# A feed-forward gate by Silu over a whole batch instead of Tanh block by block

## The chip, the cores and the metric

One core of a Trainium2 chip. The metric is the device time of the whole kernel in microseconds; less is better.

## The reference

Four batches of 256 tokens, width 256, all in float32. Two layers, each an attention-like part and a feed-forward part, with gains tanh(g):

```
x = x + tanh(g_xattn[0]) * attention(ctx: softmax(q k^T), applied to layernorm(x))
x = x + tanh(g_ffn[0])   * ffn(layernorm(x))
        # g = (x @ gate_w^T) * gate_s ; u = (x @ up_w^T) * up_s        (704 wide)
        # ffn = ((silu(g) * u) @ down_w^T) * down_s
x = x + tanh(g_xattn[1]) * state-space scan(ctx, z = layernorm(x))     (256 channels, 16 states)
x = x + tanh(g_ffn[1])   * product-key experts(layernorm(x))
```

## The kernel before, in words

Tiles have 128 partitions. The scan needs only the context, so it runs beside the first layer. Its stage is one program written out for each engine: 64 units, each one state of one of two channel halves over two batches (512 columns). Sixteen units go with one batch b of the first layer, and the tables at the head of the file (`GATES`, `MAXES`, `SHARES`, `X1_AT`, `X2_AT`, `TURNED`) say behind which unit each step of batch b or b + 1 stands in ScalarE's and VectorE's programs. Every engine works its program in order; semaphores join them.

A unit g is: ScalarE's `decay` (L574, Exp of 512 columns into one of three PSUM banks), VectorE's `scan` (L841, a TENSOR_TENSOR_SCAN; its other operand `dBu` comes from GpSimd's L392), and then the product with C. For states of even number ("kept") GpSimd makes it for both halves (L399), for the others VectorE does, from PSUM (`times_c`, L853). TensorE adds the products up (`add_y`, `add_kept`, L1169). ScalarE may make the decay of unit g once the bank of unit g - 3 is done with (L574's wait).

The feed-forward part of batch b lies on top. INTER = 704 is NI = 6 blocks of up to 128 rows (the last has 64).

- TensorE: `open_feed` computes blocks 0 and 1 by `gate_up` (L1193: two products, gate and up, 256 columns each, side by side in PSUM bank 6 or 7) and then `project` for the next batch's attention. `gate_up(b, i)` for i >= 2 waits until VectorE has written `hdn` of block i - 2, as it reuses that block's bank. `down_x2` (L1202, 24 matmuls) needs all six blocks of `hdn` and writes bank 6. Between them stand the steps of the next batch's attention (`energy`, `turn_xl`, `turn_att`, `mix`) and the added units. Behind `down_x2` come added units, then `turn_z` (L1074, batches 1 and 2), and `open_feed` of the next batch, which waits for `x2_ready`.
- ScalarE: `gate(b, i)` (L584) behind decay `GATES[b][i]`: th = Tanh(0.5 * gate_s * g) from PSUM.
- VectorE: `hidden(b, i)` behind the same scan: L859 makes ga = (th + 1) * g, L862 hdn = up * (0.5 * gate_s * up_s) * ga. Both read PSUM. `x2` (L868) adds `down_x2`'s result and takes the sums of the norm.
- ScalarE further: `copy_qk` (L465, L466) behind the first gate, `softmax_exp` (L471), `copy_xlT` (L461), `normalise` (L454), `copy_attT` (L476), the norms of x (L448), `save_y` (L590, batch 2 only), and `copy_zT` (L561) behind decay 12 of batches 1 to 3. Behind the last decay comes L633, a Silu over 1536 columns.

In units of a batch, blocks 0 to 5 stood at 1, 2, 4, 5, 7, 8 (batch 0: 3, 4, 5, 6, 8, 9); x1 at 9 (11), x2 at 13 (15; 14 in batch 3). GpSimd's first instructions are memsets; then come the small loads.

## Time and profile before

| what | us |
|---|---|
| median of 3 runs | 383.44 (381.09 to 385.42) |
| the profiled execution | 381.97 |
| its span, first to last instruction | 380.2 |
| VectorE busy | 300.2 (79%) |
| TensorE busy, matmuls | 317.6 (84%) |
| ScalarE busy | 147.0 (39%) |
| GpSimd busy | 141.9 (37%) |
| mean granted clock of TensorE | 0.936 |

The span begins with loads and the convolution (to about 46 us), goes through the scan stage (to about 188 us) and ends with the experts. PE is TensorE's matmuls, PEld its weight loads, DVE VectorE, ACT ScalarE, POOL GpSimd, SP the engine that issues most DMAs. A granted clock of 1.00 is the full 2.4 GHz. The time in brackets behind a row of a timeline is how long the engine had been idle ahead of it, and what ended that. Starts are in us from the span's start.

### The profile page before, as it was taken

To read this page: it belongs to the slowest core of one execution; us is meant where nothing else is said; L and a number is where in the kernel's file an instruction comes from. 1 tells how busy PE (TensorE), PEld (TensorE's weight loads), DVE (VectorE), ACT (ScalarE), POOL (GpSimd) and SP (SyncE) were. 2 spreads that over 40 slices of the span, in tenths; PEclk is the share of its full clock that TensorE was granted. 3 is DMA by queue.
4 is the path that set the end of the run, shared out by engine and by line. 5 is a ranking of instruction groups with operands and counts; after the bars stand their busy time and mean duration, and the time that the engine had idled before them with its cause. 6 is when DMAs were issued, how large, how long until landed. Compare 5 with 4: busy or idle time off the path is not lost.

```text
span 380.2 us, 6288 instructions
## 1 busy us (share of the span) xinstructions
PE 317.6 (84%) x2216; PEld 258.7 (68%) x2216; DVE 300.2 (79%) x767; ACT 147.0 (39%) x269; POOL 141.9 (37%) x114
## 2 busy tenths in 40 slices
PE   5866369979997997698547979789959999999797
PEld 2215247758676975676435877778948889988695
DVE  2988998996988997999973979099939995799621
ACT  1899337446825872554513422014301142113100
POOL 6200698897888887996345000000000000000000
PEclk9976689989998999989958999899989999999999
DMA  7760052463673466321000010102010111002100
GB/s 218 232 172 2 2 192 98 123 208 99 231 231 112 145 209 235 113 84 55 0 2 1 0 43 2 43 1 48 24 43 2 30 39 41 0 0 70 43 2 28
DMA packets 21097, 30.62 MB, mean 81 GB/s; under 512 B 3096, under 2 KB 11376, under 8 KB 20816
## 3 DMA queue, kind: packets, MB, share of 16 engines
q1 hardware_dynamic: 17376, 25.11, 22.0%
q10 hardware_dynamic: 3456, 5.04, 4.0%
q8 instruction: 14, 0.23, 0.3%
q0 software_dynamic: 240, 0.16, 0.2%
q14 instruction: 11, 0.09, 0.1%
HBM read 25.97 MB, written 1.18 MB: 71 GB/s over the span
## 4 chain that ended last, share of the span: by engine, by line
PE 29%; DVE 14%; issue 2%; DMA 2%; SPq 2%; ACT 1%; POOL 1%; DVEq 0%; ACTq 0%; POOLq 0%
PE ps L1314 11%; PE ps L1294 7%; PE ps L1306 6%; PE ps L1281 3%; PE ps L1267 2%; DVE sb_arena L1025 2%; DMA sb_arena<-sb_arena 2%; SPq L330 2%; DVE sb_arena L927 1%; DVE sb_top L939 1%; DVE sb_topi L944 1%; DVE sb_arena L1033 1%; DVE sb_eq L987 1%; DVE sb_eq L982 1%; DVE sb_picked L991 1%
## 5 line engine op out<-in xcount | busy, mean ns | idle before, releaser
L392 POOL TENSOR_TENSOR sb_arena<-sb_du,sb_arena 128x1024 f32<-128x1024 f32 x31 | 73.7, 2391 | 3.1 <-DVE ps L841 1.6
L1314 PE MATMUL ps<-sb_e_up,sb_arena 128*128 128x256 f32 x256 | 57.1, 382 | 1.3 <-DVE sb_arena L927 1.3
L1294 PE MATMUL ps<-sb_arena,sb_e_down 128*128 128x256 f32 x256 | 56.0, 379 | 0.7 <-ACT sb_du L650 0.7
L1314 PEld LDWEIGHTS ps<-sb_e_up,sb_arena 128*128 128x128 f32 x256 | 48.1, 190 | 8.3 <-DVE sb_arena L927 1.5
L1294 PEld LDWEIGHTS ps<-sb_arena,sb_e_down 128*128 128x128 f32 x256 | 48.6, 190 | 7.4 <-ACT sb_du L650 0.9
L574 ACT ACTIVATE ps<-sb_delta,sb_A 128x512 f32<-128x512 f32 x64 | 43.6, 688 | 20.0 <-DVE sb_arena L853 11.7
L399 POOL TENSOR_TENSOR sb_arena<-sb_arena 128x1024 f32<-128x1024 f32 x16 | 37.7, 2359 | 17.0 <-DVE sb_arena L841 16.7
L841 DVE TENSOR_TENSOR_SCAN sb_arena<-ps,sb_arena 128x512 f32<-128x512 f32 x32 | 38.2, 1210 | 4.7 <-ACT ps L574 4.7
L927 DVE TENSOR_TENSOR sb_arena<-sb_arena,ps 128x2048 f32<-128x2048 f32 x8 | 18.3, 2287 | 29.7 <-PE ps L1306 29.7
L841 DVE TENSOR_TENSOR_SCAN ps<-ps,sb_arena 128x512 f32<-128x512 f32 x32 | 38.9, 1217 | 2.9 <-ACT ps L574 2.9
L656 ACT ACTIVATE sb_arena<-ps 128x512 f32<-128x512 f32 x32 | 19.1, 597 | 54.9 <-PE ps L1294 54.9
L1193 PE MATMUL ps<-sb_x2T,sb_gate_w 128*128 128x256 f32 (+1 forms) x96 | 30.1, 443 | 8.5 <-DVE sb_hdn L862 4.6
L1169 PE MATMUL ps<-sb_ident,sb_arena 128*128 128x128 f32 x256 | 32.4, 275 | 4.5 <-DVE sb_arena L853 4.5
L1306 PE MATMUL ps<-sb_arena 128*128 128x64 bf16 x768 | 26.5, 200 | 11.1 <-DMA sb_arena<-sb_arena 8.5
L1169 PEld LDWEIGHTS ps<-sb_ident,sb_arena 128*128 128x128 f32 x256 | 28.3, 140 | 9.0 <-DVE sb_arena L853 6.2
L1306 PEld LDWEIGHTS ps<-sb_arena 128*128 128x128 bf16 x768 | 25.9, 103 | 12.5 <-issue 7.5
L1193 PEld LDWEIGHTS ps<-sb_x2T,sb_gate_w 128*128 128x128 f32 (+1 forms) x96 | 19.0, 211 | 14.9 <-DVE sb_hdn L862 5.8
L1193 PE MATMUL ps<-sb_x2T,sb_up_w 128*128 128x256 f32 (+1 forms) x96 | 28.3, 423 | 0.0
L650 ACT COPY sb_du<-ps 128x512 f32<-128x512 f32 x16 | 8.6, 589 | 44.2 <-PE ps L1267 44.2
L1202 PE MATMUL ps<-sb_down_w,sb_hdn 128*128 128x256 f32 (+1 forms) x96 | 23.8, 393 | 0.9 <-DVE sb_hdn L862 0.9
L1193 PEld LDWEIGHTS ps<-sb_x2T,sb_up_w 128*128 128x128 f32 (+1 forms) x96 | 20.3, 212 | 4.6
L853 DVE TENSOR_TENSOR sb_arena<-ps,sb_arena 128x512 f32<-128x512 f32 x32 | 22.0, 686 | 1.6
(144 smaller groups left out, 475.4 us busy)
## 6 DMA issues: line engine op xcount, KB each, us to landing
sb_arena<-bc_scratch SPq DMA_DIRECT2D x64, 256.0 KB, 3.6
sb_arena<-sb_arena SPq DMA_DIRECT2D x32, 96.0 KB, 2.2
sb_e_down<-e_downT ACTq DMA_DIRECT2D x1, 2048.0 KB, 9.2
sb_e_up<-e_up ACTq DMA_DIRECT2D x1, 2048.0 KB, 12.2
sb_x<-x SPq DMA_DIRECT2D x1, 1024.0 KB, 8.4
out<-sb_delta SPq DMA_DIRECT2D x8, 128.0 KB, 1.7
sb_gate_w<-gate_wT SPq DMA_DIRECT2D x1, 704.0 KB, 7.8
sb_up_w<-up_wT SPq DMA_DIRECT2D x1, 704.0 KB, 9.1
```

The costliest lines, as they stand in the source:

```text
L392: pool.tensor_tensor(dBu[:, slot], du[:, :, half * HT:half * HT + HT], bbc[:, slot, :].unsqueeze(1).to_broadcast([P, NC, HT]), ALU.mult).t ...
L399: pool.tensor_tensor(mine, mine, cbc[:, slot, :].unsqueeze(1).to_broadcast([P, NC, HT]), ALU.mult)\
L574: act.activation(h_ps[:, g % BANKS, :], delta[:, c, half * HT:half * HT + HT], ACT.Exp, scale=A[:, c * DS + state:c * DS + state + 1]).the ...
L841: dve.tensor_tensor_scan(h, h_ps[:, g % BANKS, :], dBu[:, g // NC % STATES, g % NC, :], 0.0, ALU.mult, ALU.add).then_inc(scanned, 1)
L853: dve.tensor_tensor(hc[:, n % SLOTS, :], h_ps[:, g % BANKS, :], cbc[:, state % STATES, :], ALU.mult)\
L927: dve.tensor_tensor(mine, mine, W_ps.rearrange("p j g r -> p r g j"), ALU.mult)\
L1169: last = pe.matmul(yT_ps[:, t // TB, t % TB, c * P:c * P + P], src[:, t * P:t * P + P], ident[:, :], is_transpose=True, start=False, stop= ...
L1193: last = pe.matmul(ps[0:m, 6 + s, n * S:n * S + S], w[:, k, i * P:i * P + m], x2T[:, k, :], start=(k == 0), stop=(k == DK_F - 1))
L1202: last = pe.matmul(down_ps_v[:, t, :], hdn[0:m, i, t * P:t * P + P], down_w[0:m, i, :], start=(i == 0), stop=(i == NI - 1))
L1294: last = pe.matmul(ps[:, 5 + n % 2, r * S:r * S + S], e_down[:, k, row * NK:row * NK + NK], xnT[:, k, :], start=(k == 0), stop=(k == DK_F ...
L1306: last = pe.matmul(W_ps[:, j], Y[:, s, j, :], XW[:, s, q, :, j], start=(q == 0), stop=(q == PARTS - 1))
L1314: last = pe.matmul(out_ps[s], GT[:, r, s * P:s * P + P], e_up[:, r, :], start=(r == 0), stop=(r == ROWS - 1))
```

## The change

ScalarE no longer takes a Tanh of each block. It copies gate and up of each block out of PSUM, scaled by gate_s and up_s, into `hdn` and a new tile `ups`, and signals `gate_copied`; TensorE's reuse of a bank hangs on that. Behind the last block's copies ScalarE runs `feed`: one Silu over blocks 0 to 3 from `hdn` into PSUM banks 6 and 7 (1024 columns), one over blocks 4 and 5 in place in `hdn` (512 columns). VectorE's `hidden` now stands once a batch, behind scan 9 (batch 0: 10): one multiply of blocks 0 to 3, PSUM by `ups` into `hdn`, and one of blocks 4 and 5, SBUF by SBUF. Blocks move to units 1, 2, 4, 5, 6, 7 (batch 0: 3 to 8), and TensorE computes blocks 4 and 5 ahead of the added units 2 and 3, with `turn_xl` between them. The missing rows of the last block are zeroed once by GpSimd. Two small constants go.

```diff
--- before.py
+++ after.py
@@ -29,7 +29,8 @@
 STATES = 4
 SLOTS = 8
 KEPT = 4
-GATES = ((3, 4, 5, 6, 8, 9), (1, 2, 4, 5, 7, 8), (1, 2, 4, 5, 7, 8), (1, 2, 4, 5, 7, 8))
+GATES = ((3, 4, 5, 6, 7, 8), (1, 2, 4, 5, 6, 7), (1, 2, 4, 5, 6, 7), (1, 2, 4, 5, 6, 7))
+FEEDS = (10, 9, 9, 9)
 MAXES = (4, 3, 3)
 SHARES = (7, 6, 6)
 X1_AT = (11, 9, 9)
@@ -62,7 +63,7 @@
         bq, bk = sb("bq", [P, 1]), sb("bk", [P, 1])
         gate_w, up_w = sb("gate_w", [P, DK_F, INTER]), sb("up_w", [P, DK_F, INTER])
         down_w = sb("down_w", [P, NI, D])
-        gate_s, up_s, half_gs, both_s = (sb(n, [P, NI]) for n in ("gate_s", "up_s", "half_gs", "both_s"))
+        gate_s, up_s = sb("gate_s", [P, NI]), sb("up_s", [P, NI])
         down_s, dsg = sb("down_s", [P, D]), sb("dsg", [P, D])
         in_w = sb("in_w", [P, DI])
         conv_w, conv_b = sb("conv_w", [P, NC, DC]), sb("conv_b", [P, NC])
@@ -92,8 +93,7 @@
         neg_max, row_sum, row_inv = sb("neg_max", [P, TB]), sb("row_sum", [P, TB]), sb("row_inv", [P, TB])
         att = sb("att", [P, TB, S])
         attT = sb("attT", [P, TB, S])
-        th = sb("th", [P, 2, S])
-        ga = sb("ga", [P, 2, S])
+        ups = sb("ups", [P, NI, S])
         x2T = sb("x2T", [P, DK_F, S])
         hdn = sb("hdn", [P, NI, S])
 
@@ -152,6 +152,7 @@
         h_ps = ps[:, HB:HB + BANKS, :]
         T_ps = ps[:, 4, :].rearrange("p (k s) -> p k s", k=2)
         mm_ps = ps[:, 5, :].rearrange("p (k s) -> p k s", k=2)
+        silu_ps = ps[:, 6:8, :].rearrange("p b (k s) -> p (b k) s", k=2)
         down_ps_v = ps[:, 6, :].rearrange("p (k s) -> p k s", k=2)
         out_ps = [ps[:, 7, 0:D], ps[:, 4, 0:D]]
         W_ps = ps[:, 0:4, :].rearrange("p b (j g r) -> p (b j) g r", g=GROUPS, r=ROWS)
@@ -165,7 +166,8 @@
         act_step, pool_step = sem("act_step"), sem("pool_step")
         front_step, attn_step, feed_step, keys_step = (sem(n + "_step") for n in ("front", "attn", "feed", "keys"))
         ld_front2, ld_small2, ld_xp = sem("ld_front2"), sem("ld_small2"), sem("ld_xp")
-        ga_scaled, d_ready, top_step = sem("ga_scaled"), sem("d_ready"), sem("top_step")
+        d_ready, top_step = sem("d_ready"), sem("top_step")
+        tail_ready, gate_copied = sem("tail_ready"), sem("gate_copied")
         dsg_ready, down_w_ready = sem("dsg_ready"), sem("down_w_ready")
         dve_passed, pool_passed = sem("dve_passed"), sem("pool_passed")
         mv_ready, veps_ready, rstd_ready, shift_ready = sem("mv_ready"), sem("veps_ready"), sem("rstd_ready"), sem("shift_ready")
@@ -350,6 +352,8 @@
         @block.gpsimd
         def _(pool):
             pool.memset(xpad[:, :, :, 0:DC - 1], 0.0).then_inc(pads_ready, 1)
+            pool.memset(hdn[:, NI - 1, :], 0.0).then_inc(tail_ready, 1)
+            pool.memset(ups[:, NI - 1, :], 0.0).then_inc(tail_ready, 1)
             pool.memset(minus_half[:, :], -0.5).then_inc(pool_step, 1)
             pool.memset(ident[:, :], 0.0).then_inc(pool_step, 1)
             pool.wait_ge(pool_step, 2)
@@ -553,6 +557,7 @@
             for c in range(NC):
                 sp_ln(1, c)
             act.wait_ge(a_ready, 1)
+            act.wait_ge(tail_ready, 2)
             act.wait_ge(spv_ready, NC)
             act.wait_ge(xlT_ready, 1)
 
@@ -578,11 +583,16 @@
 
                 m, s = chunk(i), i % 2
                 act.wait_ge(gu_ps, b * NI + i + 1)
-                if i >= 2:
-
-                    act.wait_ge(hdn_ready, b * NI + i - 1)
-                act.activation(th[0:m, s, :], ps[0:m, 6 + s, 0:S], ACT.Tanh, scale=half_gs[0:m, i:i + 1])\
-                    .then_inc(gate_act, 1)
+                act.activation(hdn[0:m, i, :], ps[0:m, 6 + s, 0:S], ACT.Copy, scale=gate_s[0:m, i:i + 1])\
+                    .then_inc(gate_copied, 1)
+                act.activation(ups[0:m, i, :], ps[0:m, 6 + s, S:2 * S], ACT.Copy, scale=up_s[0:m, i:i + 1])\
+                    .then_inc(gate_copied, 1)
+
+            def feed(b):
+
+                act.wait_ge(gate_copied, (b + 1) * 2 * NI)
+                act.activation(silu_ps, hdn[:, 0:4, :], ACT.Silu).then_inc(gate_act, 1)
+                act.activation(hdn[:, 4:NI, :], hdn[:, 4:NI, :], ACT.Silu).then_inc(gate_act, 1)
 
             def save_y():
                 all_added(act, HB)
@@ -606,6 +616,8 @@
                     for i in range(NI):
                         if now == GATES[b][i]:
                             gate(b, i)
+                    if now == GATES[b][NI - 1]:
+                        feed(b)
                     if now == GATES[b][0] and more:
                         copy_qk(b + 1)
                     if b == HB and now == GATES[b][1]:
@@ -749,9 +761,6 @@
             dve.wait_ge(consts_ready, 1)
             for c in range(NC):
                 dve.tensor_scalar(ident_d[:, c, :], ident[:, :], Dp[:, c:c + 1], None, ALU.mult).then_inc(d_ready, 1)
-            dve.tensor_scalar(half_gs[:, :], gate_s[:, :], 0.5, None, ALU.mult).then_inc(front_step, front.one())
-            dve.wait_ge(front_step, front.now())
-            dve.tensor_tensor(both_s[:, :], half_gs[:, :], up_s[:, :], ALU.mult).then_inc(front_step, front.one())
             dve.wait_ge(gains_ready, 1)
             dve.tensor_scalar(dsg[:, :], down_s[:, :], gains[:, 2:3], None, ALU.mult).then_inc(dsg_ready, 1)
 
@@ -853,14 +862,11 @@
                 dve.tensor_tensor(hc[:, n % SLOTS, :], h_ps[:, g % BANKS, :], cbc[:, state % STATES, :], ALU.mult)\
                    .then_inc(hc_ready, 1)
 
-            def hidden(b, i):
-                m, s = chunk(i), i % 2
-                dve.wait_ge(gate_act, b * NI + i + 1)
-                dve.scalar_tensor_tensor(ga[0:m, s, :], th[0:m, s, :], 1.0, ps[0:m, 6 + s, 0:S], ALU.add, ALU.mult)\
-                   .then_inc(ga_scaled, 1)
-                dve.wait_ge(ga_scaled, b * NI + i + 1)
-                dve.scalar_tensor_tensor(hdn[0:m, i, :], ps[0:m, 6 + s, S:2 * S], both_s[0:m, i:i + 1], ga[0:m, s, :],
-                                         ALU.mult, ALU.mult).then_inc(hdn_ready, 1)
+            def hidden(b):
+                dve.wait_ge(gate_act, b * 2 + 1)
+                dve.tensor_tensor(hdn[:, 0:4, :], silu_ps, ups[:, 0:4, :], ALU.mult).then_inc(hdn_ready, 1)
+                dve.wait_ge(gate_act, b * 2 + 2)
+                dve.tensor_tensor(hdn[:, 4:NI, :], hdn[:, 4:NI, :], ups[:, 4:NI, :], ALU.mult).then_inc(hdn_ready, 1)
 
             def x2(b):
                 feed.begin(b)
@@ -876,9 +882,8 @@
                     sums(front, front_step, TB, NT - TB)
                 for b in range(B):
                     more, now = b < B - 1, g - b * UNITS
-                    for i in range(NI):
-                        if now == GATES[b][i]:
-                            hidden(b, i)
+                    if now == FEEDS[b]:
+                        hidden(b)
                     if more:
                         if now == MAXES[b]:
                             row_max(b + 1)
@@ -1187,7 +1192,7 @@
                 m, s = chunk(i), i % 2
                 if i >= 2:
 
-                    pe.wait_ge(hdn_ready, b * NI + i - 1)
+                    pe.wait_ge(gate_copied, (b * NI + i - 1) * 2)
                 for n, w in enumerate((gate_w, up_w)):
                     for k in range(DK_F):
                         last = pe.matmul(ps[0:m, 6 + s, n * S:n * S + S], w[:, k, i * P:i * P + m], x2T[:, k, :],
@@ -1195,7 +1200,7 @@
                 last.then_inc(gu_ps, 1)
 
             def down_x2(b):
-                pe.wait_ge(hdn_ready, b * NI + NI)
+                pe.wait_ge(hdn_ready, b * 2 + 2)
                 for t in range(TB):
                     for i in range(NI):
                         m = chunk(i)
@@ -1220,13 +1225,13 @@
                     pe.wait_ge(y_saved, HB)
                     start_y(1)
                 gate_up(b, 3)
+                gate_up(b, 4)
+                if more:
+                    turn_xl(b + 1)
+                gate_up(b, 5)
                 add_y(b, 2)
                 add_kept(b, 0)
                 add_y(b, 3)
-                if more:
-                    turn_xl(b + 1)
-                gate_up(b, 4)
-                gate_up(b, 5)
                 add_y(b, 6)
                 add_kept(b, 1)
                 if more:
```

## Rows read from the trace of the kernel before

**Rows 1.** Windows: busy us (instructions) of PE, PEld, DVE, ACT, POOL; clock, DMA.

```profile
46.60:187.90 141.30, 122.27 (x650) 98.19 (x648) 128.63 (x199) 76.31 (x145) 118.72 (x78) 0.95 0.44 144
...
160.40:163.40 3.00, 3.00 (x8) 2.42 (x9) 2.96 (x5) 0.00 (x0) 3.00 (x2) 0.60 0.04 15
```

**Rows 2.** Waits (us, times, longest): stage 46:188, then ACT at 89.1:99.3 and 123.8:135.4.

```profile
ACT sb_th L584 <- PE ps L1193: 16.5, 14, 3.8
...
ACT sb_th L584 <- PE ps L1193: 1.4, 3, 0.7
...
ACT sb_th L584 <- PE ps L1193: 1.9, 1, 1.9
```

**Rows 3.** Timeline of batch 1: start us, us, engine, line, operation.

```profile
81.34 0.67 DVE L868 TENSOR_TENSOR sb_x<-sb_x,ps 128x512 f32<-128x512 f32 x1
...
89.11 0.69 ACT L574 ACTIVATE ps<-sb_delta,sb_A 128x512 f32<-128x512 f32 x1
89.72 0.47 ACT L584 ACTIVATE sb_th<-ps,sb_half_gs 128x256 f32<-128x256 f32 x1
...
99.23 0.68 ACT L574 ACTIVATE ps<-sb_delta,sb_A 128x512 f32<-128x512 f32 x1
...
103.14 1.21 DVE L841 TENSOR_TENSOR_SCAN sb_arena<-ps,sb_arena 128x512 f32<-128x512 f32 x1
...
105.50 5.93 PE L1202 MATMUL ps<-sb_down_w,sb_hdn 128*128 128x256 f32 x24
...
113.85 0.70 ACT L574 ACTIVATE ps<-sb_delta,sb_A 128x512 f32<-128x512 f32 x1
...
114.58 1.22 DVE L841 TENSOR_TENSOR_SCAN sb_arena<-ps,sb_arena 128x512 f32<-128x512 f32 x1 [1.39 <-ACT ps L574]
```

**Rows 4.** Groups of VectorE by line: count, then busy us, mean ns, idle before.

```profile
L853 DVE TENSOR_TENSOR sb_arena<-ps,sb_arena 128x512 f32<-128x512 f32 x32 | 22.0, 686 | 1.6
...
L927 DVE TENSOR_TENSOR sb_arena<-sb_arena,ps 128x2048 f32<-128x2048 f32 x8 | 18.3, 2287 | 29.7 <-PE ps L1306 29.7
...
L862 DVE SCALAR_TENSOR_TENSOR sb_hdn<-ps,sb_both_s,sb_ga 128x256 f32<-128x256 f32 (+1 forms) x24 | 11.6, 483 | 0.8
L859 DVE SCALAR_TENSOR_TENSOR sb_ga<-sb_th,ps 128x256 f32<-128x256 f32 (+1 forms) x24 | 9.6, 398 | 0.0
```

**Rows 5.** Timeline at 43 to 47: VectorE's multiplies of two SBUF tiles, GpSimd's.

```profile
43.29 0.69 DVE L825 TENSOR_TENSOR sb_arena<-sb_du,sb_arena 128x512 f32<-128x512 f32 x1
...
43.90 2.83 DVE L825 TENSOR_TENSOR sb_arena<-sb_du,sb_arena 128x512 f32<-128x512 f32 x1
...
43.33 7.94 POOL L392 TENSOR_TENSOR sb_arena<-sb_du,sb_arena 128x1024 f32<-128x1024 f32 x3 [1.49 <-DVE sb_du L784]
```

**Rows 6.** Timeline of ScalarE at the end of the stage.

```profile
181.30 0.69 ACT L574 ACTIVATE ps<-sb_delta,sb_A 128x512 f32<-128x512 f32 x1 [0.44 <-DVE sb_arena L841]
182.01 1.28 ACT L633 ACT_TABLE_LOAD   x1
183.30 1.48 ACT L633 ACTIVATE sb_u<-sb_u 128x1536 f32<-128x1536 f32 x1
```

**Rows 7.** Timeline of batch 2.

```profile
123.86 0.69 ACT L574 ACTIVATE ps<-sb_delta,sb_A 128x512 f32<-128x512 f32 x1
...
135.30 0.70 ACT L574 ACTIVATE ps<-sb_delta,sb_A 128x512 f32<-128x512 f32 x1
...
141.26 5.93 PE L1202 MATMUL ps<-sb_down_w,sb_hdn 128*128 128x256 f32 x24
```

**Rows 8.** Timeline of batch 0.

```profile
58.39 1.09 ACT L448 ACTIVATE sb_xl<-sb_x,sb_shift,sb_rstd 128x256 f32<-128x256 f32 x2 [5.34 <-POOL sb_shift L375]
...
71.80 0.69 DVE L853 TENSOR_TENSOR sb_arena<-ps,sb_arena 128x512 f32<-128x512 f32 x1
```

**Rows 9.** Timeline of batch 3: TensorE's added units, and the scan behind the last gate work.

```profile
156.38 1.91 PE L1169 MATMUL ps<-sb_ident,sb_arena 128*128 128x128 f32 x16
...
176.23 1.20 DVE L841 TENSOR_TENSOR_SCAN ps<-ps,sb_arena 128x512 f32<-128x512 f32 x1
```

## Prediction, made before the changed kernel was run

> **What bounds the kernel now.** I read the windows by stage first, then the waits inside the stage of the change, then the timeline of one batch engine by engine, then the groups for prices. The change lives in the scan stage, 46.6 to 187.9 us. There VectorE is busy 128.6 of 141.3 us, GpSimd 118.7, TensorE 122.3, ScalarE only 76.3 [rows 1]. The averages hide that each batch has two halves. In units 0 to 8 VectorE is nearly never idle, while ScalarE waits 16.5 us in all for the gate and up products, since TensorE may refill a gate bank only once VectorE has written `hdn` [rows 2]. In units 9 to 13 the chain is TensorE's: `down_x2` (5.93 us) starts at 105.50, behind it come the added units and `turn_z`, then ScalarE's `copy_zT`, and only then its next decay, so scan 13 starts at 114.58 after 1.39 us of waiting [rows 3]. That is 9.08 us from the start of `down_x2` to scan 13; batch 2 repeats it. The next batch's gate products wait for the x2 that follows this scan. So two things move the end: when ScalarE delivers decays 8 and 9, and when `down_x2` starts.
>
> **VectorE's part.** Out: 24 pairs of L859 and L862, 0.398 + 0.483 = 0.88 us each, 5.3 us a batch, 21.2 us in all [rows 4]. In, per batch: a multiply 128x1024 with one PSUM operand and one 128x512 with both operands in SBUF. The first is not in the trace; the same instruction takes 0.686 us at 512 columns and 2.287 at 2048 [rows 4], so 1.22 by the line between them; it blocks the next one for some 1.13. It could hardly lie outside 0.9 to 1.4. The second takes 0.69 alone, but L825 shows the same form at 2.83 us when it starts at 43.90 with a GpSimd multiply (from 43.33) under way, against 0.69 for the one before it; GpSimd's three took 7.94 us [rows 5]. So it waits for the GpSimd multiply in flight, 0 to 2.14 us. GpSimd is busy 118.7 of 141.3 us [rows 1] and multiplies at the moment a kept state is scanned. In batches 1 to 3 hidden stands behind scan 9, which releases a GpSimd multiply; 1.13 us later, when the second multiply comes, some 1.25 us of it are left. In batch 0 it stands behind scan 10, one unit later, and meets the start of the next: 2.1 us. Sum of this lock: 2.1 + 3 x 1.25 = 5.9 us; bounds 0 and 4 x 2.14 = 8.6. On balance VectorE gains 21.2 - 4 x (1.22 + 0.69) - 5.9 = 7.7 us, but only where it is the late one.
>
> **ScalarE's part.** Consecutive instructions overlap by 0.08 to 0.1 us (a decay of 0.69 starts at 89.11, the next instruction at 89.72 [rows 3]), so one Tanh of 0.47 blocks ScalarE for 0.37. It becomes two scaled Copies of the same shape and source; I take the same price for each, bounds 0.3 and 0.5. A block costs 0.74 in place of 0.37. Then `feed`: Silu on 1024 and on 512 columns. L633's Silu takes 1.48 us at 1536 columns and a decay 0.69 at 512 [rows 6], so 1.08 and 0.69, in sequence 1.6 us. Silu and Exp don't share a table here: at the end of the stage a table load of 1.28 us stands between the last decay and the Silu of L633 [rows 6]. The changed kernel goes to Silu and back to the decays' Exp in each batch, eight loads, 8 x 1.29 = 10.3 us. With 0.12 for the last copy to end, one feed holds ScalarE for 0.12 + 1.29 + 1.6 + 1.29 = 4.3 us, in which no decay runs.
> The row shows no pause beside the load itself: the decay ends at 181.99, the load runs from 182.01, the Silu starts at 183.30 [rows 6].
> The Trainium skill (ScalarE: Activation LUTs, What ACT_TABLE_LOAD costs) adds a drain of about 1.38 us to the 1.28 of each switch; by that rule the eight would cost 11 us more. It is kept as a rival below.
>
> **Batch 1, worked through.** Its gate products start when x2 of batch 0 is there (81.34), and the decay behind `copy_qk` starts at 89.11 [rows 3]; nothing ahead of that changes. Decay 8 started 10.12 us later, at 99.23, with 1.4 us of waiting for gate products in between [rows 2, 3]. Gate copies now free the banks, so that waiting goes (-1.4); blocks 1 to 4 cost 0.37 more each (+1.5); block 5 has been moved ahead of decay 8 (+0.74), and feed too (+4.3): 15.2 us, decay 8 starts at 104.3. Scans follow a decay's start by 0.73 (113.85 to 114.58 [rows 3]), so scan 8 starts at 105.0. VectorE would have been there much earlier: scan 8 was at 103.14 [rows 3], less five blocks of 0.88 it could be at 98.7. The bound has changed hands; ScalarE is 6.3 us late, and what VectorE saved before it is worth nothing.
> Behind decay 8 stand the two normalising Copies (0.80; the pair is 0.90 us long less the overlap) and decay 9 (0.61), so scan 9 starts 2.14 us after decay 8 does; hidden begins at 3.28, its first multiply blocks to 4.41, the second ends at 5.1, TensorE sees it at 5.15: `down_x2` starts at 109.45 against 105.50, +4.0 us without the lock. What hangs behind it (9.08 us to scan 13) stays.
>
> **The other batches.** Batch 2: the decay behind `copy_qk` at 123.86, decay 8 at 135.30, so 11.44 us with 1.9 of waiting [rows 2, 7]. After: 11.44 - 1.9 + 1.5 + 0.74 + 4.3 = 16.1, and 1.2 more because ScalarE now reaches block 3 while TensorE still opens the second half's y: 17.3. `down_x2` at 123.86 + 17.3 + 5.15 = 146.3 against 141.26 [rows 7]: +5.0.
> Batch 0: ScalarE's normalising waits for GpSimd until 58.39 as before [rows 8]; decays start again at 59.4. To decay 9 ScalarE needs four decays (2.4), four blocks (3.0), the softmax's Exp and `copy_xlT` (1.4) and feed (4.3): 70.6. With the normalising Copies decay 10 starts at 72.0, scan 10 at 72.75, hidden runs 73.9 to 75.7. VectorE needed 9.54 us from the product behind scan 10 (71.80, [rows 8]) to x2 (81.34); now 75.7 + 9.54 = 85.2: +3.9.
> Batch 3 has no attention beside it. TensorE's add of the last units ends at 158.3 [rows 9], four blocks at 0.86 us a product follow to 165.2, ScalarE is through block 5 at 166.6 and through feed at 170.9; scan 8 at 171.6, scan 9 at 172.75, hidden to 175.7. The scan that stood behind the last gate's work started at 176.23 [rows 9], so x2 comes half a us earlier: -0.5.
> Sum: 3.9 + 4.0 + 5.0 - 0.5 = +12.4 us, and the lock, which stands on this path each time, +5.9.
>
> **TensorE's clock.** While feed runs, TensorE runs dry for 3 to 4 us. From 160.4 to 163.4, right behind a wait for `hdn`, the granted clock was 0.60 [rows 1], mostly the lower of its two levels (1.2 against 2.4 GHz): 3 x 0.40 = 1.2 us lost. Here it would fall on `turn_att`, `mix` and the start of `down_x2`; `mix` has some 1.5 us to spare against a locked multiply, so most is swallowed. I take 0.7 in all; bounds 0 and 4 x 1.2 = 4.8.
>
> **At nothing:** two memsets on GpSimd ahead of its loads (it then idles for many us, and ScalarE's first need of them is long after); two constants less on VectorE; the narrower wait of `down_x2`. Without that cover each is worth at most 0.5 us. The table load ahead of L633 stays. The later stage is a chain that only shifts.
>
> **Sum.** 12.4 + 5.9 + 0.7 = +19.0 us. The profiled execution took 381.97 us (span 380.2), 1.47 under the median of 383.44; 381.97 + 19.0 = 401.0, and by the median it would be 402.4. I say 401.
>
> **Rivals.**
> *VectorE stays the bound (faster).* If the three PSUM banks of decays carried the scans over feed, VectorE would gain its 7.7 us and more where it now waits: 21.2 - 4 x 1.82 - 5.9 = 8 to 14 us, 381.97 - 9 = 373. For it: 128.6 us busy. Against: three decays cover some 4 us of scans, feed takes 4.3 after ScalarE is already behind. It decides if decay 8 starts less than 8.9 us (15.2 - 6.3) after the one behind `copy_qk` in batch 1. Chance 0.06.
> *No measurable change.* Half of the above, or no lock and no loads: 381.97 + 12.4 - 10.3 = 384. Chance 0.05.
> *No reloads in the loop*, the tables of Silu serving Exp: 401.0 - 10.3 = 390.7. Against: a load stands at every such switch in the trace [rows 6]. Chance 0.05.
> *The pipeline empties at each switch*, a pause as long as the load again, 8 x 1.28 = 10.3: 411. Against: the gaps of 0.02 us around the load [rows 6]. Chance 0.05.
> The Trainium skill's page of ScalarE's LUTs has this as the drain; by its figure the time would be 412, and no row here agrees so far.
> The forecast holds the remaining 0.79.
>
> **Range.** Low: the sum without lock and clock is 394.4; I reach to 390.5 to take in the case without reloads. High: 12.4 + 8.6 + 4.8 = 25.8, 407.8, and 1.2 for the schedules worked: 409. What a measurement can tell from no change is about 1%, 3.8 us: faster 0.06, same 0.05, slower 0.89.
>
> **What would show it.** Right: eight more table loads of 1.28 us, on ScalarE in pairs around two Silus; in batches 1 and 2 idle time of VectorE before scans 6 to 9 that ends with a decay, 6 us or so each; waits of ScalarE for L1193 nearly gone; `down_x2` at 4 to 7 us later behind its batch's start; a second multiply of hidden at 1.9 to 2.8 us. Wrong: decay 8 on time with VectorE without idle time; hidden's multiply at 0.69; pauses around the loads; batch 3 slower by as much as the others.

## The result, and the profile after

Slower. The changed kernel took 404.11 us (median of 4 runs, 400.09 to 409.80) against 382.26 for the kernel before in the same session (380.29 to 385.42): a ratio of 1.046, interval 1.033 to 1.059 (two of the four runs, 408.00 and 409.80, ran at a lower mean granted clock, 0.89, and are left out of the ratio, so it is lower than that of the two medians). The profiled execution took 400.22 us with a span of 398.4, 18.2 us more than the span before; the mean granted clock was 0.914 in place of 0.936. The forecast was 401.0, worked out from the profiled execution before.

Busy times come first: the engine totals, then the scan stage by engine, as in [rows 1]. Columns are stretch and length, then busy us of PE, PEld, DVE, ACT and POOL with their instruction counts, granted clock, DMA share and GB/s.

```profile
PE 322.6 (81%) x2216; PEld 263.3 (66%) x2216; DVE 293.9 (74%) x725; ACT 171.8 (43%) x309; POOL 143.6 (36%) x116
```

```profile
46.60:205.90 159.30, 127.85 (x637) 102.28 (x635) 120.63 (x156) 100.47 (x183) 118.86 (x76) 0.88 0.40 127
```

The stage is 18 us longer. VectorE does 8.0 us less in it (120.6 against 128.6), so the work the change meant to take off VectorE did go. ScalarE does 24.2 us more and is still the least busy of the four: no sum of busy time shows what the kernel now waits for. The waits of the same stretch do (engine, what waits, for what: us in total, times, longest):

```profile
POOL sb_arena L403 <- DVE sb_arena L850: 31.8, 11, 6.8
DVE sb_arena L850 <- ACT ps L579: 23.8, 10, 5.8
...
PE ps L1079 <- ACT sb_att L458: 11.5, 3, 4.0
...
DVE ps L850 <- ACT ps L579: 7.9, 9, 2.4
...
PE ps L1207 <- DVE sb_hdn L869: 6.4, 2, 5.8
...
ACT sb_hdn L586 <- PE ps L1198: 6.0, 7, 1.6
```

VectorE's scans (L850) now wait 31.7 us in all for decays (L579), where they waited 7.6. GpSimd and TensorE wait behind them. ScalarE's own wait for gate products fell from 16.5 [rows 2] to 6.0 us. The groups give the price of each new part (line, engine, operation and tile, count | busy us, mean ns | idle before):

```profile
L588 ACT ACTIVATE sb_ups<-ps,sb_up_s 128x256 f32<-128x256 f32 (+1 forms) x24 | 11.3, 470 | 0.0
L586 ACT ACTIVATE sb_hdn<-ps,sb_gate_s 128x256 f32<-128x256 f32 (+1 forms) x24 | 11.2, 468 | 6.0 <-PE ps L1198 6.0
...
L594 ACT ACT_TABLE_LOAD x4 | 5.1, 1283 | 0.1
L579 ACT ACT_TABLE_LOAD x4 | 5.1, 1283 | 0.1
L594 ACT ACTIVATE ps<-sb_hdn 128x1024 f32<-128x1024 f32 x4 | 4.1, 1028 | 0.0
```

The eight loads stand there, 10.3 us on ScalarE. Batch 1's timeline shows where they lie (start, us, engine, line, operation; in brackets the idle time before and what ended it). It answers to [rows 3], whose decay 8 stood at 99.23 and `down_x2` at 105.50:

```profile
94.30 0.69 ACT L579 ACTIVATE ps<-sb_delta,sb_A 128x512 f32<-128x512 f32 x1
...
105.51 1.28 ACT L594 ACT_TABLE_LOAD   x1
...
106.81 1.03 ACT L594 ACTIVATE ps<-sb_hdn 128x1024 f32<-128x1024 f32 x1
...
107.77 0.61 ACT L595 ACTIVATE sb_hdn<-sb_hdn 128x512 f32<-128x512 f32 x1
108.40 1.28 ACT L579 ACT_TABLE_LOAD   x1
109.70 0.69 ACT L579 ACTIVATE ps<-sb_delta,sb_A 128x512 f32<-128x512 f32 x1
...
110.42 1.22 DVE L850 TENSOR_TENSOR_SCAN sb_arena<-ps,sb_arena 128x512 f32<-128x512 f32 x1 [3.25 <-ACT ps L579]
...
111.27 1.11 PE L1079 MATMUL ps<-sb_ident,sb_att 128*128 128x128 f32 x4 [4.03 <-ACT sb_att L458]
...
112.97 1.20 DVE L867 TENSOR_TENSOR sb_hdn<-ps,sb_ups 128x1024 f32<-128x1024 f32 x1
...
113.06 2.56 PE L1118 MATMUL ps<-sb_attT,sb_xlT 128*128 128x256 f32 x8
113.19 2.36 POOL L403 TENSOR_TENSOR sb_arena<-sb_arena 128x1024 f32<-128x1024 f32 x1 [4.46 <-DVE sb_arena L850]
114.08 2.02 DVE L869 TENSOR_TENSOR sb_hdn<-sb_hdn,sb_ups 128x512 f32<-128x512 f32 x1
...
116.16 6.03 PE L1207 MATMUL ps<-sb_down_w,sb_hdn 128*128 128x256 f32 x24 [0.54 <-DVE sb_hdn L869]
```

Read it from the top: the decay behind `copy_qk` at 94.30, decay 8 at 109.70, so 15.4 us (10.12 before); `feed` holds ScalarE from 105.51 to 109.70; scan 8 had been waiting 3.25 us, `turn_att` (L1079) 4.03 us. The multiply with both operands in SBUF takes 2.02 us, ending with the GpSimd product that began at 113.19.

In the timeline of batch 0 TensorE is seen at its lower clock (1.2 against 2.4 GHz):

```profile
60.70 2.07 PE L1198 MATMUL ps<-sb_x2T,sb_gate_w 128*128 128x256 f32 x4 [3.56 <-ACT sb_ups L588]
...
62.56 1.91 PE L1198 MATMUL ps<-sb_x2T,sb_up_w 128*128 128x256 f32 x4
...
64.51 0.47 ACT L586 ACTIVATE sb_hdn<-ps,sb_gate_s 128x256 f32<-128x256 f32 x1 [1.04 <-PE ps L1198]
...
76.20 3.78 PE L1118 MATMUL ps<-sb_attT,sb_xlT 128*128 128x256 f32 x8
...
77.23 0.68 DVE L869 TENSOR_TENSOR sb_hdn<-sb_hdn,sb_ups 128x512 f32<-128x512 f32 x1
77.25 2.87 POOL L396 TENSOR_TENSOR sb_arena<-sb_du,sb_arena 128x1024 f32<-128x1024 f32 x1
```

and in the windows of batch 0's `mix` and batch 3's `down_x2`:

```profile
75.00:80.00 5.00, 5.00 (x16) 4.06 (x15) 4.65 (x5) 2.48 (x4) 5.00 (x2) 0.50 0.25 74
...
195.00:203.00 8.00, 7.98 (x24) 5.60 (x24) 6.99 (x7) 4.38 (x5) 1.80 (x1) 0.71 0.00 0
```

After 3.56 us of idle time a gate product of four matmuls took 2.07 us, where it takes 1.03 at full clock; `mix` (L1118), eight matmuls, 3.78 at a granted 0.50. Batch 3's `down_x2` took 8.24 us behind 5.82 us of waiting for `hdn`, against 5.93 in [rows 3].

The start of `x2` sums up each batch:

| batch | before | after | later in all | by this batch | forecast (shift + lock) |
|---|---|---|---|---|---|
| 0 | 81.34 | 87.86 | 6.5 | +6.5 | 3.9 + 2.1 |
| 1 | 115.72 | 126.48 | 10.8 | +4.2 | 4.0 + 1.25 |
| 2 | 151.48 | 169.03 | 17.6 | +6.8 | 5.0 + 1.25 |
| 3 | 183.41 | 203.30 | 19.9 | +2.3 | -0.5 + 1.25 |

Behind the last x2 the kernel is 1.7 us shorter (195.1 against 196.8), which makes the 18.2 of the span. That stretch has the same code in every kernel here, and took from 194.5 to 199.9 us in the thirteen profiled executions, so a difference of this size in it says nothing about the change.

### The profile page after: what moved, and what is told of

It reads as the page before. It is cut to its first block and busy times, and to the rows that moved or that the text cites. A ratio compares the mean times of both kernels' runs of the same rounds, so it can differ in the third digit from the quotient of the medians.

```text
span 398.4 us, 6272 instructions
## 1 busy us (share of the span) xinstructions
PE 322.6 (81%) x2216; PEld 263.3 (66%) x2216; DVE 293.9 (74%) x725; ACT 171.8 (43%) x309; POOL 143.6 (36%) x116
## 5 line engine op out<-in xcount | busy, mean ns | idle before, releaser
L396 POOL TENSOR_TENSOR sb_arena<-sb_du,sb_arena 128x1024 f32<-128x1024 f32 x31 | 75.0, 2433 | 5.3 <-DVE ps L850 3.8
L1299 PE MATMUL ps<-sb_arena,sb_e_down 128*128 128x256 f32 x256 | 57.7, 387 | 0.7 <-ACT sb_du L662 0.7
L850 DVE TENSOR_TENSOR_SCAN sb_arena<-ps,sb_arena 128x512 f32<-128x512 f32 x32 | 37.9, 1211 | 23.8 <-ACT ps L579 23.8
L1299 PEld LDWEIGHTS ps<-sb_arena,sb_e_down 128*128 128x128 f32 x256 | 49.7, 195 | 8.0 <-ACT sb_du L662 0.9
L579 ACT ACTIVATE ps<-sb_delta,sb_A 128x512 f32<-128x512 f32 x64 | 43.5, 691 | 18.7 <-DVE sb_arena L862 14.0
L850 DVE TENSOR_TENSOR_SCAN ps<-ps,sb_arena 128x512 f32<-128x512 f32 x32 | 39.0, 1219 | 8.1 <-ACT ps L579 7.9
L1198 PE MATMUL ps<-sb_x2T,sb_gate_w 128*128 128x256 f32 (+1 forms) x96 | 29.1, 432 | 6.6 <-ACT sb_ups L588 3.6
L1174 PEld LDWEIGHTS ps<-sb_ident,sb_arena 128*128 128x128 f32 x256 | 29.3, 145 | 7.1 <-issue 2.5
L1311 PE MATMUL ps<-sb_arena 128*128 128x64 bf16 x768 | 24.9, 196 | 10.2 <-DMA sb_arena<-sb_arena 7.6
L1311 PEld LDWEIGHTS ps<-sb_arena 128*128 128x128 bf16 x768 | 24.4, 100 | 11.6 <-issue 7.6
L1207 PE MATMUL ps<-sb_down_w,sb_hdn 128*128 128x256 f32 (+1 forms) x96 | 26.3, 423 | 6.4 <-DVE sb_hdn L869 6.4
L1207 PEld LDWEIGHTS ps<-sb_down_w,sb_hdn 128*128 128x128 f32 (+1 forms) x96 | 18.8, 207 | 13.8 <-DVE sb_hdn L869 7.0
L1198 PE MATMUL ps<-sb_x2T,sb_up_w 128*128 128x256 f32 (+1 forms) x96 | 27.2, 410 | 0.0
L862 DVE TENSOR_TENSOR sb_arena<-ps,sb_arena 128x512 f32<-128x512 f32 x32 | 22.0, 689 | 2.6 <-PE ps L1174 0.4
```

Source lines behind the costliest of these rows:

```text
L396: pool.tensor_tensor(dBu[:, slot], du[:, :, half * HT:half * HT + HT], bbc[:, slot, :].unsqueeze(1).to_broadcast([P, NC, HT]), ALU.mult).t ...
L579: act.activation(h_ps[:, g % BANKS, :], delta[:, c, half * HT:half * HT + HT], ACT.Exp, scale=A[:, c * DS + state:c * DS + state + 1]).the ...
L850: dve.tensor_tensor_scan(h, h_ps[:, g % BANKS, :], dBu[:, g // NC % STATES, g % NC, :], 0.0, ALU.mult, ALU.add).then_inc(scanned, 1)
L862: dve.tensor_tensor(hc[:, n % SLOTS, :], h_ps[:, g % BANKS, :], cbc[:, state % STATES, :], ALU.mult)\
L1174: last = pe.matmul(yT_ps[:, t // TB, t % TB, c * P:c * P + P], src[:, t * P:t * P + P], ident[:, :], is_transpose=True, start=False, stop= ...
L1198: last = pe.matmul(ps[0:m, 6 + s, n * S:n * S + S], w[:, k, i * P:i * P + m], x2T[:, k, :], start=(k == 0), stop=(k == DK_F - 1))
```

## The experiments

Ratios are to the kernel before, measured beside each. "Changed" means the changed kernel.

**The table loads.** Changed, with Tanh in both places of `feed`, a function of the same shapes that needs no load; it leaves out the Silu.

```diff
-                act.activation(silu_ps, hdn[:, 0:4, :], ACT.Silu).then_inc(gate_act, 1)
-                act.activation(hdn[:, 4:NI, :], hdn[:, 4:NI, :], ACT.Silu).then_inc(gate_act, 1)
+                act.activation(silu_ps, hdn[:, 0:4, :], ACT.Tanh).then_inc(gate_act, 1)
+                act.activation(hdn[:, 4:NI, :], hdn[:, 4:NI, :], ACT.Tanh).then_inc(gate_act, 1)
```

> The changed kernel with Tanh in place of both Silus of feed, so the output lacks the factor g of the gate; every instruction keeps its shape and place, and Tanh shares the decays' table, so the eight table loads (8 x 1.28 us) should go. Theory (ScalarE's stretch up to decay 8 is the bound of each batch): about 2.6 us less per batch on the path, some 10 us in all, 400.2 - 10 = 390 (ratio to before near 1.022); decay 8 comes 12.8 us behind the decay after copy_qk in batch 1 instead of 15.4. Rival (the loads lie beside TensorE's slow, late products and VectorE's waits, and cost little): under 3 us, above 397.

Measured: 391.55 us, ratio 1.023 (1.012 to 1.034); the profiled execution 390.50, 9.7 less than the changed kernel's. Decay 8 of batch 1 starts 12.71 us after the one behind `copy_qk` instead of 15.40. Its timeline in batch 1:

```profile
102.14 1.03 ACT L594 ACTIVATE ps<-sb_hdn 128x1024 f32<-128x1024 f32 x1
...
105.18 0.66 PE L1079 MATMUL ps<-sb_ident,sb_att 128*128 128x128 f32 x4 [1.34 <-ACT sb_att L458]
...
106.51 1.99 PE L1118 MATMUL ps<-sb_attT,sb_xlT 128*128 128x256 f32 x8 [0.24 <-ACT sb_attT L480]
...
107.99 2.01 DVE L869 TENSOR_TENSOR sb_hdn<-sb_hdn,sb_ups 128x512 f32<-128x512 f32 x1
...
110.06 6.03 PE L1207 MATMUL ps<-sb_down_w,sb_hdn 128*128 128x256 f32 x24 [1.55 <-DVE sb_hdn L869]
```

So the loads, with the lower clock that follows them on TensorE, are about half of the loss by the ratios. Up to the last x2 (190.81 against 203.30) the profiles differ by 12.5 us, 3.0 to 3.3 in each batch; behind it this execution took 197.9 us against 195.1. TensorE waits 1.34 us instead of 4.03, `turn_att` and `mix` run at full clock, and only now does `down_x2` wait 1.55 us for the locked multiply.

**The lock.** Changed, with the second multiply reading PSUM; blocks 4 and 5 so take the gates of 2 and 3, and the Silu of blocks 4 and 5 isn't used.

```diff
-                dve.tensor_tensor(hdn[:, 4:NI, :], hdn[:, 4:NI, :], ups[:, 4:NI, :], ALU.mult)
+                dve.tensor_tensor(hdn[:, 4:NI, :], silu_ps[:, 2:4, :], ups[:, 4:NI, :], ALU.mult)
```

> The changed kernel with one operand of hidden's second multiply read from PSUM (blocks 2 and 3 of the Silu instead of blocks 4 and 5), so the output is not the reference's for blocks 4 and 5. It should take 0.69 us in every batch instead of 2.0 in batches 1 to 3. Theory of the prediction (this lock stands on the path at full price): 3 x 1.33 = 4 us less, 396. Rival (mix, late and at half clock, ends as late as the locked multiply, so only 0.5 us of batch 1 and 1.3 of batch 3 are on the path): 2 us less or none, 398 to 400.

Measured: 401.87 us, 1.052 (1.041 to 1.062), profiled 400.65: no gain. The multiply did shrink in batches 1 to 3 (in batch 0 it had taken 0.68 already), and in batches 1 and 2 `down_x2` still started within 0.4 us of where it had. Batch 1:

```profile
114.40 0.68 DVE L869 TENSOR_TENSOR sb_hdn<-ps,sb_ups 128x512 f32<-128x512 f32 x1
115.83 5.93 PE L1207 MATMUL ps<-sb_down_w,sb_hdn 128*128 128x256 f32 x24
```

Hidden ends at 115.08, `down_x2` follows at 115.83 without idle time, as TensorE is in `mix` until then (from 113.38). By x2 of batch 2 nothing is left of the gain (169.02 against 169.03). Batch 3 has no `mix`: in the changed kernel TensorE idles 5.82 us until the locked multiply ends, so there its extra 1.33 us is on the path. This run can't show that gain, as the batch's first gate products differ. The changed kernel's first, then this one's:

```profile
170.40 1.10 PE L1198 MATMUL ps<-sb_x2T,sb_gate_w 128*128 128x256 f32 x4 [0.77 <-ACT sb_x2T L484]
171.33 1.03 PE L1198 MATMUL ps<-sb_x2T,sb_up_w 128*128 128x256 f32 x4
```

```profile
170.59 2.05 PE L1198 MATMUL ps<-sb_x2T,sb_gate_w 128*128 128x256 f32 x4 [0.77 <-ACT sb_x2T L484]
172.43 1.91 PE L1198 MATMUL ps<-sb_x2T,sb_up_w 128*128 128x256 f32 x4
```

From 169 to 174 us the granted clock was 1.00 there and 0.53 here, and hidden of batch 3 starts 2.5 us later (194.30 against 191.84). So of the 5.9 us of the forecast the waits put 0.54 (batch 1) and 1.33 (batch 3) on the path, at most some 1.9 us.

**Both.** The two edits above in one kernel, to see whether the lock has a price once `mix` is fast.

> The edits of a1_tanh_feed and a2_no_lock together (output not the reference's, as there). In a1_tanh_feed TensorE waited 1.55 us for hidden's locked multiply ahead of down_x2 in batches 1 and 2 and 3.2 in batch 3, since mix then ran at full clock. If the lock only hid behind the slow mix, it is on the path now: 1.3 us less in each of batches 1, 2 and 3, 4 us below a1_tanh_feed, ratio to before near 1.012. Rival (the lock is never on the path): as a1_tanh_feed, 1.023.

Measured: 388.56 us, 1.016 (1.013 to 1.020). Against Tanh alone, `down_x2` starts 1.3 us earlier in batch 1 (108.72 for 110.06) and 2.8 in batch 2 (146.76 for 149.54), so some 1.4 by each batch. It now waits 0.22 us, and the last x2 stands at 189.13 against 190.81, only 1.7 us earlier, as batch 3's first gate products ran at the lower clock here (2.05 us against 1.10), which again makes hidden 2.5 us later behind x2 of batch 2. The medians lie 3.0 us apart, with intervals that overlap. By these rows the whole lock is on the path, some 1.4 us in each of batches 1 to 3, only after the loads are gone: the two inputs of `down_x2`, the free TensorE and `hdn`, then come within 1.5 us of each other.

**Keeping TensorE busy, too much.** Changed, with 32 matmuls on the identity ahead of `turn_att` and 14 ahead of batch 3's `down_x2`.

```diff
                 if more:
+                    pe.wait_ge(xlT_ready, b + 2)
+                    pe.wait_ge(exp_ready, (b + 1) * TB + TB)
+                    keep_busy(32)
                     turn_att(b + 1)
...
                     turn_z(b - 1)
+                    pe.wait_ge(zT_ready, b)
+                    keep_busy(14)
                 down_x2(b)
```

> The changed kernel with 32 matmuls of 128 columns put into the idle time of TensorE ahead of turn_att (batches 0 to 2) and 14 ahead of down_x2 in batch 3, results overwritten. If the low granted clock after the idle time costs time on the path, turn_att and mix run at full speed (mix 1.9 us instead of 3.8, 2.6 and 3.6) and down_x2 of batch 3 takes 6 to 7 us instead of 8.2: 2 to 5 us less, 395 to 398. Rival (slow clock is hidden behind the locked multiply, or the added matmuls themselves delay turn_att): no change, 399 to 401.

Measured: 406.88 us, 1.067 (1.061 to 1.074). The experiment was mis-sized. Its timeline in batch 0:

```profile
70.77 7.31 PE L1220 MATMUL ps<-sb_ident 128*128 128x128 f32 x64
77.92 0.60 PE L1079 MATMUL ps<-sb_ident,sb_att 128*128 128x128 f32 x4
...
79.19 1.99 PE L1118 MATMUL ps<-sb_attT,sb_xlT 128*128 128x256 f32 x8 [0.24 <-ACT sb_attT L480]
81.03 5.93 PE L1207 MATMUL ps<-sb_down_w,sb_hdn 128*128 128x256 f32 x24
```

Each filler is two instructions and the 32 take 7.31 us, twice the gap, so `turn_att` starts 3.5 us late. It shows that `mix` takes 1.99 behind them, and nothing about the net.

**All three edits** (Tanh, no lock, that filler).

> All three edits together: no table loads, second multiply without two SBUF operands, TensorE kept busy (output not the reference's, as in the single edits). If the three are the whole cost beyond the doubled ScalarE copies: batch 1 and 2 come 2.6 + 1.3 us earlier each, batch 0 2.6 + 1.7, batch 3 3 to 4, in all 14 to 17 us, 383 to 386, near the kernel before. If the doubled copies and the wait for two SBUF or PSUM halves are a cost of their own: it stays at 388 to 391.

Measured: 405.71 us, 1.063 (1.057 to 1.070), the last x2 behind the same overlong filler. Inconclusive for the same reason.

**Keeping TensorE busy, the right length.** Changed, with 16 such matmuls ahead of `turn_att` (behind the same two waits), and in batch 3 ahead of `turn_z`, there with no wait of their own.

```diff
                 if more:
+                    pe.wait_ge(xlT_ready, b + 2)
+                    pe.wait_ge(exp_ready, (b + 1) * TB + TB)
+                    keep_busy(16)
                     turn_att(b + 1)
...
                 if not more:
+                    keep_busy(16)
                     turn_z(b - 1)
```

> As a3_warm, but with 16 added matmuls (3.6 us by the 7.31 us that 32 took there) where TensorE idled 3.4 to 4.3 us, and in batch 3 ahead of turn_z. If the clock costs time on the path: mix at 1.9 us instead of 3.8 in batch 0 (1.7 us earlier), 0.5 in batch 1, 0.4 in batch 2, down_x2 of batch 3 at 7 us or less instead of 8.2: 3 to 4 us less than the changed kernel, 396 to 397. Rival (the clock is not worth anything on the path, or something else comes late): 399 to 401.

Measured: 402.89 us, 1.053 (1.051 to 1.056), profiled 404.99. In batches 0 to 2 `mix` takes 1.99 us in each, and x2 starts 1.8, 2.1 and 2.3 us earlier than in the changed kernel (a running total). But 1.3 of this was there ahead of the first filler, at decay 9 (71.56 against 72.84): two of batch 0's gate products ran faster, for no reason in the edit (1.52 us in place of 2.07, and 1.08 in place of 1.65). So the filler bought some 1.1 us over the three batches. In batch 3 it is given back, first by gate products at a granted 0.52 (2.05 us for the first in place of 1.10; hidden starts at 191.98 against 191.84), then in `down_x2`. The two `down_x2` of batches 1 and 3 in its timeline, and the window of the second:

```profile
114.02 6.03 PE L1207 MATMUL ps<-sb_down_w,sb_hdn 128*128 128x256 f32 x24 [1.55 <-DVE sb_hdn L869]
...
195.16 10.54 PE L1207 MATMUL ps<-sb_down_w,sb_hdn 128*128 128x256 f32 x24 [4.03 <-DVE sb_hdn L869]
```

```profile
195.00:205.70 10.70, 10.54 (x25) 7.12 (x26) 7.13 (x8) 4.84 (x5) 2.35 (x1) 0.56 0.00 0
```

Batch 3's `down_x2` ran at a granted 0.56 and took 10.54 us (8.24 in the changed kernel), and the last x2 stands at 205.73 against 203.30. A `mix` at the lower clock costs some 1.1 us over batches 0 to 2, and filling those gaps didn't make the kernel faster. Whether the filler brought on batch 3's low clock stays open: two kernels without it (the ones without the lock) had the same slow gate products there.

**The new places alone.** Before, with the new `GATES` and the new order on TensorE (in `GATES` the last two entries of a batch become 6 and 7, in batch 0 7 and 8).

```diff
                 gate_up(b, 3)
-                add_y(b, 2)
-                add_kept(b, 0)
-                add_y(b, 3)
+                gate_up(b, 4)
                 if more:
                     turn_xl(b + 1)
-                gate_up(b, 4)
                 gate_up(b, 5)
+                add_y(b, 2)
+                add_kept(b, 0)
+                add_y(b, 3)
```

> The kernel before with only the new places: blocks 4 and 5 one unit earlier, and TensorE's products of them ahead of the added units 2 and 3. Theory (places alone are worth nothing; the loss is ScalarE's): within 1 us of before. Rival (moving the products ahead of the added units delays them and the products with C): 2 us or more slower.

Measured: 384.43 us, 1.0074 (1.0036 to 1.0113), 10 runs. "Within 1 us" missed, the rival held: 2.8 us, and `turn_att` of batch 1 at 103.77 against 102.08, behind added units that now come later. In the changed kernel those end at 107.24 and `turn_att` waits for ScalarE until 111.27, so there this price is covered.

**The extra Copy alone.** Before, with one scaled Copy more per block.

```diff
+                act.activation(spare_t[0:m, s, :], ps[0:m, 6 + s, S:2 * S], ACT.Copy, scale=up_s[0:m, i:i + 1])
                 act.activation(th[0:m, s, :], ps[0:m, 6 + s, 0:S], ACT.Tanh, scale=half_gs[0:m, i:i + 1])\
```

> The kernel before with one more Copy of 256 columns out of PSUM per block on ScalarE, 24 x 0.37 = 8.9 us more work there, its result unused, the rest unchanged. Theory (in the kernel before VectorE holds the path in the first half of a batch and ScalarE's extra work fits into its waits): 0 to 2 us slower. Rival (any work added to ScalarE shows in full, since its decays feed the scans): 7 to 9 us slower, near 390.

Measured: 382.25 us, 1.0022 (0.9995 to 1.005), 10 runs. In the kernel before, 24 Copies (11.3 us of busy time) cost nothing that is told from zero; ScalarE takes them out of its waiting for gate products, which falls from 16.5 to 11.3 us.

**Feed later.** Changed, with `feed` behind `copy_attT` in batches 0 to 2, so that the normalising and `turn_att` come first.

```diff
-                    if now == GATES[b][NI - 1]:
-                        feed(b)
...
+                        if now == SHARES[b] + 3:
+                            feed(b)
                         if now == X1_AT[b] + 4:
...
+                    if not more and now == GATES[b][NI - 1]:
+                        feed(b)
```

> The changed kernel with feed moved behind copy_attT (batches 0 to 2; batch 3 as it is), that is behind decays 8 and 9 instead of ahead of them; same instructions, all table loads kept. If the place of the 4.3 us of feed ahead of the next attention is what costs (it delays decays 8 and 9, the normalising Copies, turn_att and mix), then mix runs beside feed, TensorE idles less, and down_x2 waits for hidden alone: 2 to 3 us earlier in each of batches 0 to 2, 392 to 395 (changed kernel 400.2). Rival (the amount of ScalarE's work per batch is what counts, wherever it stands): 398 to 401.

Measured: 396.70 us, 1.043 (1.038 to 1.048); the profiled execution, 392.45, was the fastest of its six. Its timeline in batch 1:

```profile
105.17 0.60 PE L1081 MATMUL ps<-sb_ident,sb_att 128*128 128x128 f32 x4
...
106.44 1.99 PE L1120 MATMUL ps<-sb_attT,sb_xlT 128*128 128x256 f32 x8 [0.24 <-ACT sb_attT L480]
107.70 1.03 ACT L594 ACTIVATE ps<-sb_hdn 128x1024 f32<-128x1024 f32 x1
...
109.90 0.68 DVE L871 TENSOR_TENSOR sb_hdn<-sb_hdn,sb_ups 128x512 f32<-128x512 f32 x1
110.64 6.03 PE L1209 MATMUL ps<-sb_down_w,sb_hdn 128*128 128x256 f32 x24 [2.20 <-DVE sb_hdn L871]
```

`turn_att` no longer waits and `down_x2` comes 5.5 us earlier than in the changed kernel (110.64 against 116.16), 4.0 of it since x2 of batch 0. In batch 2 TensorE then waits 4.11 us for `hdn` and `down_x2` takes 8.34. The gain isn't settled: the intervals of the ratios overlap and the ratios differ by 1 us, the medians of the runs behind them by 3.5 (396.6 against 400.2), the two profiled executions by 7.8. The rows show that part of the wait was the place of `feed`, not its size; what that is worth in time isn't shown.

**Feed later, without loads and lock.** That kernel with Tanh and the PSUM multiply.

> As d1_feed_later, with Tanh for Silu and the second multiply of hidden without two SBUF operands (output not the reference's). It shows what is left of the loss once loads, lock and place are gone. Theory (these three are the whole loss): 380 to 383, as before. Rival (the doubled copies and the new order keep a price of their own): 384 to 387, as c2_tanh_nolock less 1.

Measured: 384.58 us, 1.0105 (1.0065 to 1.0144), 10 runs; the rival's 384 to 387 held. What is left, 1.0%, is about the sum of the new places (0.7%) and the Copies (0.2%); that it is these two isn't shown.

**Another way to spare VectorE.** Before, with 0.5 gate_s up_s multiplied once into `down_w` by GpSimd, so that L862 becomes a plain multiply.

```diff
-                dve.scalar_tensor_tensor(hdn[0:m, i, :], ps[0:m, 6 + s, S:2 * S], both_s[0:m, i:i + 1], ga[0:m, s, :],
-                                         ALU.mult, ALU.mult).then_inc(hdn_ready, 1)
+                dve.tensor_tensor(hdn[0:m, i, :], ps[0:m, 6 + s, S:2 * S], ga[0:m, s, :], ALU.mult).then_inc(hdn_ready, 1)
```

> The kernel before with the factor 0.5 * gate_s * up_s folded into the rows of down_w once, by GpSimd while it idles, so that L862 is a plain multiply out of PSUM without a scalar from a tile: 0.40 us instead of 0.48, 24 times, 2 us less for VectorE in the halves where it is the bound. Theory: 1 to 1.5 us faster, ratio 0.996. Rival (the 3 us multiply of GpSimd holds VectorE's two-tensor operations at 21 to 26 us, on the path of the first stage, or the gain is swallowed): 0 to 1 us slower.

Measured: 381.50 us, 1.0014 (0.9985 to 1.0044), 12 runs: no difference, though each of 24 instructions is 60 ns shorter (423 against 483 [rows 4]). That is 1.4 us, and GpSimd's 3.07 us product with `down_w` stood beside two front instructions of VectorE, which took 2.21 us for the two. None of the eleven kernels beats the one before.

## Why the prediction was right, and where its steps missed

**The direction and the mechanism held.** ScalarE, with 39% of the span busy before, became the late engine at the one place where everything hangs on it. From the decay behind `copy_qk` to decay 8: forecast 15.2 and 17.3 us in batches 1 and 2, measured 15.4 and 17.2. `feed`'s 4.3 us was 4.19 between the loads' start and the next decay, 4.3 with the last copy. The loads took 1283 ns each with gaps of 0.02 us, and taking them out gave 9.7 us by the profiles, 12.5 up to the last x2, against 10.3 of load time: with them went part of the lower clock. The Trainium skill (ScalarE: Activation LUTs, What ACT_TABLE_LOAD costs) adds a drain of 1.38 us to each, which would make an estimated 21 us of eight switches; neither the gaps of 0.02 us nor the 12.5 us have room for it. The rival in which the pipeline empties falls, as does the one without reloads, and the one in which VectorE stays the bound: it needed decay 8 in under 8.9 us.

**The lock was put on the path, and for the most part wasn't.** "Sum of this lock: 2.1 + 3 x 1.25 = 5.9 us", "which stands on this path each time": the duration was right in batches 1 to 3 (2.02 us) and wrong in batch 0, where hidden came just ahead of GpSimd's product and took 0.68, the product 2.87 instead. But taking it away gained nothing measurable, and by the waits at most some 1.9 us of it were on the path, 0.54 in batch 1 and 1.33 in batch 3. This is the step that missed: it took `mix` as having 1.5 us to spare. At full clock it has (`down_x2` waits 1.55 us in the Tanh kernel), but at the lower clock `mix` took 2.56 to 3.78 us and ended within 0.5 us of the locked multiply in batch 1 and behind it in batch 2.

**The clock term was too small.** 0.7 us was taken, with 4.8 as its upper bound. Against the durations at full clock, batch 0's two gate products lost 1.9 us, `mix` 1.8, 0.6 and 1.6 in batches 0 to 2, and batch 3's `down_x2` 2.3. Not all of it is on the path: the three slow `mix` were worth some 1.1 us (the 16 matmuls), and two gate products of batch 0, where they ran faster, most of 1.3. Where it is on the path, it stands in the lock's place. "So most is swallowed" was the wrong half of that sentence.

**"Nothing ahead of that changes" was wrong by 1.3 us in the kernel's favour**: from x2 of batch 0 to the decay behind `copy_qk` took 6.44 us in batch 1 instead of 7.77. With it batch 1 came out at +4.2.

**The batches.** Batch 0 was 6.5 against 6.0, but by the half-clock gate products and a slow `mix`, not by the lock: decay 9 came at 72.84 instead of the forecast 70.6. Batch 3 was +2.3 against +0.75, mostly by `down_x2`'s clock. The tail took 1.7 us less, where the forecast let it only shift; that is within what this stretch differs by from one execution to another. Beyond the 12.4 us of shifts the forecast had 6.6 for lock and clock. Measured were 7.5 up to batch 3's x2 and 1.7 less behind it, so 5.8. The two totals lie close, but the lock's 5.9 stood in for losses that were TensorE's clock; that the total came within 1 us of the profiled execution is in part luck.

**The new places** were taken as free apart from block 5. Alone they cost 2.8 us; in the changed kernel `feed` covers it. That was cover, not a zero, and 1.0% was left once loads, lock and the place of `feed` were gone.

**ScalarE's wait for gate products** was to be nearly gone. 6.0 of 16.5 us stayed, 2.3 of it in batch 0 behind the slow products.

## What to carry to other kernels

The busy share says which engine has room, not which one is late: find the chain that joins the engines once per round, and ask what a block of 4 us on it does to the one that feeds it. A function from another table set in a steady loop costs two loads per round, and each stands with its whole length on the chain if it stands ahead of something that others wait for; moving it behind the last thing they need is worth trying before shrinking it. And a stall on TensorE can cost twice, once as waiting and once in the instructions behind it: price these at the lower clock before another term is put on the same path, as the two hide each other. Before two kernels are compared by one batch, compare the granted clock in it: the same products at the lower clock moved everything behind them by 2.5 us.

## What the runs showed of the hardware

- A VectorE multiply 128x512 with both operands in SBUF took 2.02 us with a GpSimd product under way and 0.68 with one operand in PSUM at the same place. Where VectorE came first, it took 0.68 and GpSimd's product 2.87 in place of 2.35. The Trainium skill (SBUF — State Buffer, Who interferes with whom) has the rule that the port pair which VectorE and GpSimd share is an exclusive lock, and that a VectorE instruction with two SBUF inputs meets in it a GpSimd instruction that reads SBUF; these rows agree.
- Behind filler matmuls `mix` ran at full clock in three batches (1.99 us), yet a later `down_x2` in the same execution, behind 4.03 us of idle time, was granted 0.56 and took 10.54 us. Why that one came out lower than the 0.71 of the changed kernel stays open.
- The same gate products behind the same idle times (1.93 us ahead of the turning of x (L1079), 0.77 ahead of the products) were granted 1.00 in the changed kernel and 0.53 in the one without the lock, in batch 3, with TensorE at full clock ahead of the idle time in both. What decides it stays open.
- Two matmul groups of the same shape can differ by two to one within one execution (1.03 and 2.07 us), so a mean over a group hides what a stall costs.
